# Four layers on eight cores: scores over all 128 rows, a decoding with matmuls, direct rows for the parts of keys and queries, and a new order

**Profiler page.** One profiled execution on the slowest core, in us unless ns is written; L12 is line 12 of the kernel. 1 busy time (PEld: TensorE's weight loads), 2 busy tenths in 40 slices (PEclk: granted clock), 3 DMA queues, 4 the chain that ended last, 5 costly groups with the idle time before them and its releaser, 6 DMA issues.

```text
span 557.2 us, 11266 instructions; the slowest of 8 cores (549.5 to 557.2 us)
## 1 busy us (share of the span) xinstructions
PE 513.6 (92%) x3951; PEld 343.0 (62%) x3952; DVE 383.2 (69%) x1137; ACT 315.7 (57%) x677; POOL 131.9 (24%) x194
## 2 busy tenths in 40 slices
PE   5889869988889999999989999999999999999995
PEld 5788756776455576478676555646657465644442
DVE  6978835569899971564589999867798878242121
ACT  4277624767788565335458776654467995522110
POOL 2134311462252040124024421422302010000000
PEclk9989997999899999999999999999999999999998
DMA  5940091267325003006576104006564240000000
GB/s 162 239 145 13 20 319 59 76 162 203 94 61 172 4 6 130 0 2 191 168 228 178 56 24 151 1 3 190 117 233 104 51 143 3 2 1 0 0 1 38
DMA packets 57689, 52.23 MB, mean 94 GB/s; under 512 B 17698, under 2 KB 47778, under 8 KB 57506
## 3 DMA queue, kind: packets, MB, share of 16 engines
q1 hardware_dynamic: 57634, 51.52, 31.2%
HBM read 40.52 MB, written 10.75 MB: 92 GB/s over the span
## 4 chain that ended last, share of the span: by engine, by line
PE 57%; DVE 13%; issue 9%; DMA 9%; ACT 6%; SPq 3%; POOL 2%; POOLq 0%; DVEq 0%; ACTq 0%
PE ps L1707 9%; PE ps L1815 9%; PE ps L1684 7%; PE ps L1718 4%; PE ps L1766 4%; DVE peaks L2467 3%; DMA bias_ys<-in_ffn_by 3%; DMA big<-in_fp_scales 3%; PE ps L1740 3%; PE ps L1775 3%; SPq L1374 2%; PE ps L1657 2%; PE ps L1830 2%; DMA scr_q<-qp 2%; PE ps L1555 2%
## 5 line engine op out<-in xcount | busy, mean ns | idle before, releaser
L2467 DVE TENSOR_REDUCE peaks<-ps 128x4 f32<-128x512 f32 (+2 forms) x208 | 135.2, 679 | 13.0 <-PE ps L1653 5.8
L2005 ACT ACTIVATE area<-ps 128x512 f32<-128x512 f32 x208 | 111.9, 614 | 28.3 <-PE ps L1684 26.4
L1684 PE MATMUL ps<-qt,kt 99*128 99x128 bf16 (+1 forms) x576 | 70.3, 244 | 3.6 <-ACT area L2005 2.7
L2235 POOL TENSOR_SCALAR_AFFINE_SELECT area<-area 128x512 f32<-128x512 f32 x64 | 40.5, 645 | 97.7 <-ACT area L2005 97.6
L1707 PE MATMUL ps<-area,vs 128*32 128x128 f32 (+1 forms) x1152 | 63.1, 330 | 0.3 <-ACT area L2005 0.3
L1684 PEld LDWEIGHTS ps<-qt,kt 99*128 99x128 bf16 x576 | 43.2, 98 | 31.3 <-ACT area L2005 10.4
L1837 PE MATMUL ps<-ident 128*128 128x128 f32 x358 | 52.5, 289 | 5.0 <-DMA ident<-in_ident 5.0
L1837 PEld LDWEIGHTS ps<-ident 128*128 128x128 f32 x358 | 47.3, 202 | 5.5 <-DMA ident<-in_ident 5.0
L1988 ACT ACTIVATE ps<-cbf 128x512 f32<-128x512 bf16 x64 | 38.5, 607 | 16.9 <-DVE peaks L2467 14.3
L1740 PE MATMUL ps<-xt,wp 128*128 128x256 f32 x176 | 42.9, 385 | 0.4 <-ACT xt L2023 0.2
L1707 PEld LDWEIGHTS ps<-area,vs 128*32 128x32 f32 x1152 | 27.9, 109 | 22.4 <-issue 8.5
(11 more groups left out here) (265 smaller groups left out, 957.5 us busy)
## 6 DMA issues: line engine op xcount, KB each, us to landing
qt<-scr_q SPq DMA_DIRECT2D x16, 384.0 KB, 3.7
big<-in_ffn_gu SPq DMA_DIRECT2D x10, 512.0 KB, 9.0
wp<-in_attn_w SPq DMA_DIRECT2D x3, 1536.0 KB, 9.9
big<-in_ffn_w SPq DMA_DIRECT2D x1, 3072.0 KB, 13.1
wd<-in_attn_w SPq DMA_DIRECT2D x3, 1024.0 KB, 5.7
scr_q<-qp SPq DMA_DIRECT2D x16, 192.0 KB, 2.4
kt<-scr_k SPq DMA_DIRECT2D x6, 384.0 KB, 4.0
scr_q<-qp SPq DMA_DIRECT2D x16, 128.0 KB, 2.6
```

Source lines behind the costliest of these rows:

```text
L1684: mm = pe.matmul(bank[:, at:at + width(n) - lo], kt[0:SROWS, attn_of(n) % 2, g % 8, key * P:(key + 1) * P], qt[0:SROWS, p % QSLOTS, GQ * ( ...
L2005: act.activation(probs[:, at * 512:(at + 1) * 512], bank_of("exp", g, i), ACT.Exp, scale=1.0 / 16 if attn_of(g // 8) == 1 else 0.25).then_ ...
L2235: pool.affine_select(block_, block_, [[0, GQ], [1, P]], ALU.is_ge, zero, base=0, channel_multiplier=-1).then_inc(made["cut"], 1)
L2467: dve.tensor_reduce(to, blocks, AX.X, ALU.max, negate=True).then_inc(made["negmax"], 1)
```

**Timings so far.**

| what | value |
| --- | --- |
| median of 3 runs (us) | 560.18 (558.25 to 581.3) |
| the profiled execution's own time (us) | 558.91 |
| its span on the slowest core, core 4 (us) | 557.2 |
| spans of the eight cores (us) | 549.5 to 557.2 |
| PE busy | 513.6 us, 92% |
| DVE, ACT, POOL busy | 383.2, 315.7, 131.9 us |
| granted TensorE clock of the cores, mean | 0.983 to 0.992 |

**Computes.**

```python
x = L0_attn_x
x = _layernorm(x + _L0_attn_ref(x, ...))      # a four-layer state-space model, width 64
x = _layernorm(x + _L0_ffn_ref(x, scales, q)) # a product with 4-bit weights
x = _layernorm(x + _L1_attn_ref(x, ...))      # causal attention, 32 heads of 16, rope
x = _layernorm(x + _L1_ffn_ref(x, ...))       # silu(x1) * x2, with biases
x = _layernorm(x + _L2_attn_ref(x, ...))
x = _layernorm(x + _L2_ffn_ref(x, ...))       # base product and two of eight experts
x = _layernorm(x + _L3_attn_ref(x, ...))
x = _layernorm(x + _L3_ffn_ref(x, ...))

# the 4-bit weights:
FP4_VALUES = [0, .5, 1, 1.5, 2, 3, 4, 6, -0, -.5, -1, -1.5, -2, -3, -4, -6]
w = (FP4_VALUES[q].reshape(O, I // 16, 16) * scales[:, :, None]).reshape(O, I).astype(bf16)
```

**Modification.** The exponent's scores contract over all 128 rows, of which the last 29 are cleared once. The codes become seven scaled Relu pieces in bf16 on ScalarE for each of four parts; TensorE adds them up by matmuls with plus or minus the identity, and VectorE multiplies the sum by the scales. The wait for codes is parted from that for the scales, and the small gate bias (bf1) is loaded at the start with a semaphore of its own instead of with the weights of the gated layer. The parts of keys, and of all queries but those of three chunks, are copied by SyncE straight into their rows of kt and qt; three slots hold parts where there were two. The planner's model of the clock is finer, the rule for filler follows it, and the offsets that set the order (SHIFTS) are new. The selections of the layers take two instructions instead of four.

```diff
-CODES = 8
+CODES = 4
+PIECES = ((0.5, 0.0, 1), (0.5, -2.0, 1), (1.0, -6.0, 1), (8.0, -56.0, -1), (5.5, -44.0, 1), (0.5, -6.0, -1), (1.0, -14.0, -1))
...
+PARTS, RESTS = 3, 2
+VIA_DRAM = (5, 6, 7)
+KEY_ROWS, QUERY_ROWS = ((0, 1, 2), (3, 4), (5,)), ((0, 3, 5), (1, 4), (2,))
-BUSY_BANK, BUSY_NS, MARGIN = 5, 223, 270
+BUSY_BANK, BUSY_NS, MARGINS = 5, 223, (0, 300)
...
-                while clock.ends(free["PE"], BUSY_NS) + MARGIN <= begin:
+                while free["PE"] + BUSY_NS / clock.rate(int(free["PE"] / clock.BIN + 1e-9)) + clock.margin(free["PE"]) <= begin:
...
-        qp = sb("qp", [P, 2, 3, S], BF16)
+        qp = sb("qp", [P, PARTS, 3, S], BF16)
...
-                load("ffn1", (wf1, ins["ffn1_w"].rearrange("(c p) n -> p c n", p=P)), (bf1[:], ins["ffn1_b"]),
+                load("ffn1", (wf1, ins["ffn1_w"].rearrange("(c p) n -> p c n", p=P)),
                      (bias_of["ffn1"], ins["ffn1_by"].broadcast_to((P, D))))
...
+            def part_to_rows(n, c, part):
+
+                slot, w = flow.slot[n, c], width_of(n, c)
...
+                for row in rows_of(c, part):
+                    sp.dma_start(to[HD * row:HD * (row + 1)], qp[:, slot, part, 0:w]).then_inc(landing, 16)
...
-            load("fp4", (codes, ins["fp4_codes"]))
+            load("codes", (codes, ins["fp4_codes"]))
             for c in range(DC):
-                load("fp4", (scl4[:, c * D:(c + 1) * D],
+                load("scales", (scl4[:, c * D:(c + 1) * D],
...
+            load("bias1", (bf1[:], ins["ffn1_b"]))
...
+            def add_piece(part, i):
+                pe.wait_ge(made["piece"], counted("piece", part, i))
...
+                mm = pe.matmul(bank_of("codesum", part), eyes[:, 0 if PIECES[i][2] > 0 else 1], slots[len(PIECES) * part + i],
+                               start=(i == 0), stop=(i == len(PIECES) - 1))
...
-                    mm = pe.matmul(bank[:, at:at + width(n) - lo], kt[0:SROWS, attn_of(n) % 2, g % 8, key * P:(key + 1) * P],
-                                   qt[0:SROWS, p % QSLOTS, GQ * (g % 2) + h_, lo:width(n)],
+                    mm = pe.matmul(bank[:, at:at + width(n) - lo], kt[:, attn_of(n) % 2, g % 8, key * P:(key + 1) * P],
+                                   qt[:, p % QSLOTS, GQ * (g % 2) + h_, lo:width(n)],
...
-                act.activation(codes.bitcast(F32)[:, cols], dq2[:, cols], ACT.Relu, bias=steps_at[:, 1:2])
-                act.activation(dq3[:, cols], dq2[:, cols], ACT.Relu, bias=steps_at[:, 2:3], scale=2.0
-                               ).then_inc(made["steps"], 1)
+                if i == 0:
+                    act.activation(to, of, ACT.Copy, scale=scale).then_inc(made["piece"], 1)
+                else:
+                    act.activation(to, of, ACT.Relu, bias=bias, scale=scale).then_inc(made["piece"], 1)
...
+                dve.wait_ge(made["codesum_full"], counted("codesum_full", part))
+                dve.wait_ge(weights["scales"], 64)
+                dve.tensor_tensor(wq.rearrange("p c n -> p (c n)")[:, cols], bank_of("codesum", part), scl4[:, cols], ALU.mult).then_inc(made["decode"], 1)
...
             def half_bias():
-                dve.wait_ge(weights["ffn1"], 48)
+                dve.wait_ge(weights["bias1"], 16)
                 dve.tensor_scalar(bf1h[:], bf1[:, 0, :], 0.5, None, ALU.mult).then_inc(made["half_bias"], 1)
```

More of the change, by code:

```diff
@@ L152, in arrived @@
     items += [("tab", m) for m in range(1, 10)] + [("outer", l, k) for l in range(NL) for k in range(3)]
-    return items + [("centre_out", k) for k in range(3)]
+    return items + [("clear_rows",)] + [("centre_out", k) for k in range(3)]
 def layer(l, q):
@@ L290 @@
 BY_BATCH = ("turn", "scan", "hq", "hs", "hr", "hx", "th", "ut", "mod", "hm", "f", "ft", "hd")
-OWN = ("offset", "stepped", "least", "first_part", "left", "second_part", "inverse", "spread", "turned", "gated", "gate_done", "turn", "scan",
+OWN = ("least", "first_part", "left", "second_part", "inverse", "spread", "turned", "gated", "gate_done", "turn", "scan",
        "sums", "squares", "moments", "outer", "cosine")
@@ L411, in pieces @@
     if kind in ("sel", "begin", "half_bias", "centre_in"):
-        return [("DVE", kind, (), {"sel": 650, "begin": 600, "half_bias": 77, "centre_in": 920}[kind])]
+        return [("DVE", kind, (), {"sel": 450, "begin": 600, "half_bias": 77, "centre_in": 920}[kind])]
     if kind == "centre_out":
         return [("DVE", kind, k, 790)]
+    if kind == "clear_rows":
+        return [("SP", "clear_rows", (), 100)]
+    if kind == "eyes":
+        return [("ACT", "eyes", (), 330)]
     if kind == "decode":
-        return [("ACT", "sign", k, 705), ("POOL", "signed", k, 740), ("DVE", "mag", k, 334), ("ACT", "steps", k, 801),
-                ("DVE", "offset", k, 335), ("DVE", "stepped", k, 334), ("DVE", "decode", k, 337)]
+        return [item for i in range(len(PIECES)) for item in (("ACT", "piece", k + (i,), 568 if i else 477), ("PE", "codesum", k + (i,), 222))
+                ] + [("DVE", "decode", k, 610)]
     if kind == "y":
@@ L437, in pieces @@
                 ("DVE", "rope", k, dve_ns(w)), ("ACT", "hi", k, act_ns(w) + 46), ("DVE", "rest", k, dve_ns(w)),
-                ("ACT", "mid", k, act_ns(w) + 46), ("POOL", "lo", k, pool_ns(w) - 55), ("SP", "cw", k, 1430)]
+                ("ACT", "mid", k, act_ns(w) + 46), ("POOL", "lo", k, pool_ns(w) - 55)] + (
+                    [("SP", "put", k + (part,), 480 * (3 - part)) for part in range(3)] if straight(*k) else [("SP", "cw", k, 1430)])
     if kind == "silu":
@@ L457 @@
 LAG = {"PE": 56, "DVE": 36, "ACT": 38, "POOL": 78, "SP": 60}
-SHARED = ("outer", "turn", "scan", "mod", "mag", "offset", "stepped", "decode", "rope", "rest", "ctn", "sums", "squares", "stats",
+SHARED = ("outer", "turn", "scan", "mod", "rope", "rest", "ctn", "sums", "squares", "stats",
           "first_part", "left", "second_part", "split", "spread", "xn", "xs", "fxn", "gate_done", "gated", "pick")
@@ L463, in shares_port, with straight, rows_of, landed @@
     return engine == "POOL" or engine == "DVE" and name in SHARED
-MOVES = {"load_ffn1": 9522, "cw": 1132, "shift_in": 34, "keys": 1092, "queries": 1092, "load_proj": 4369, "load_dense": 2913,
+MOVES = {"clear_rows": 2600, "put": 250, "load_ffn1": 13000, "cw": 1132, "shift_in": 34, "keys": 1092, "queries": 1092, "load_proj": 4369, "load_dense": 2913,
          "load_rope": 728, "load_experts": 5198, "load_dn": 4369, "load_gu": 2912, "store": 728}
 SETOUT, LANDING = {"cw": -600, "load_ffn1": -300, "load_gu": -300, "load_experts": -700}, 900
+def straight(n, c):
+    return c == CH - 1 or NPAIR * n + c not in VIA_DRAM
+def rows_of(c, part):
+    return (KEY_ROWS if c == CH - 1 else QUERY_ROWS)[part]
+def landed(n, c):
+    if c == CH - 1:
+        return 96 * attn_of(n)
+    p = NPAIR * n + c
+    return sum(96 if straight(*divmod(q, NPAIR)) else 16 for q in range(p % QSLOTS, p + 1, QSLOTS))
 def chunk_before(n, c):
@@ L495, in rope_table_of, with slot_free @@
     return min(attn_of(n), 2)
+def slot_free(p):
+    before = p - QSLOTS
+    return [("exp_full", (2 * before + 1, UNITS_EXP[before // NPAIR] - 1))] if before >= 0 else []
 def order_of(engine, name, k):
@@ L538, in order_of @@
         return [("win_in", ())]
+    if name == "eyes":
+        return []
     if name in ("sel", "centre_out"):
@@ L542, in order_of @@
         return [("out_in", ())]
+    if name == "clear_rows":
+        return [("outer", (NL - 1, 2))]
     if name == "half_bias":
-        return [("load_ffn1", ())]
+        return [("bias1_in", ())]
     if name == "f":
@@ L559, in order_of @@
         return [("qm_full", k)] + ([("summed", ("q",) + before)] if n else [("inh_full", (NB - 1,))])
[L560 to L567, removed]
+    if name == "piece":
+        return [("codes_in", ())]
+    if name == "codesum":
+        return [("piece", k), ("eyes", ())]
     if name == "decode":
-        return [("stepped", k), ("signed", k)]
+        return [("codesum_full", k), ("scales_in", ())]
     if name == "max":
@@ L720, in order_of @@
         return [("lo", k)]
-    if name == "keys":
-        return [("cw", (n, CH - 1))] + ([("exp_full", (15, UNITS_EXP[1] - 1))] if late(n) else [])
+    if name == "put":
+        free = []
+        if k[2] == 0 and k[1] == CH - 1:
+            free = [("exp_full", (15, UNITS_EXP[1] - 1))] if late(n) else []
+        elif k[2] == 0:
+            free = slot_free(NPAIR * n + k[1])
+        return [(("hi", "mid", "lo")[k[2]], k[:2])] + free
     if name == "queries":
-        before = [("exp_full", (2 * (n - QSLOTS) + 1, UNITS_EXP[(n - QSLOTS) // NPAIR] - 1))] if n >= QSLOTS else []
-        return [("cw", (n // NPAIR, n % NPAIR))] + before
+        return [("cw", (n // NPAIR, n % NPAIR))] + slot_free(n)
     if name == "load_proj":
@@ L759, in signals, with activity, rate @@
         return [(name, k + (j,)) for j in range(TJ)]
+    if name == "put":
+        if k[2] < 2:
+            return []
```

(154 more changed lines are left out.)

243 lines of the change are left out of this document (112 added, 131 removed), and 28 rows, old and new, of the table SHIFTS.

**Estimate beforehand.** A chain of waits was taken to bound the kernel up to about 142 us, TensorE's work from 263 us on. Gains of 14, 5, 6, 3 and 1 us took 29 us off 560: 531 us, between 519 and 545.

**Outcome.** The edit cost 1.1% of the run time.

The kernel with the change takes 565.68 us (median of four runs, 565.33 to 566.99) where the kernel before takes 560.44. The ratio is 1.0114 with an interval of 1.0071 to 1.0158: slower by about 1%, and not the 531 us that were forecast.

The account below looks back on a forecast made before the run.

Parts of the forecast that it names:

- The 128-row scores and the new filler rule: TensorE's granted clock: 128-row scores and the new filler rule raise it a little, for 1 us gained.
- Freeing VectorE's halving of the gate bias: First gated layer: the bias halving's 15.04 us wait for the 3 MB weight load goes, for 14 us gained.
- Decoding that waits for the codes alone and leaves VectorE: Front, 28 to 67 us: ScalarE starts on codes alone, VectorE loses some 11 us of work; 5 us gained.
- Parts copied straight into their rows, and a third slot for them: Parts' path through DRAM: direct rows and third slot gain 6 us before first attention, 3 us before second layer's.
- From 263 us on TensorE is at work, and its sum stays.: The rest of the kernel, from 263 us on: TensorE is at work and its sum stays, so no gain.
- a way to 563 us: Strongest way to slower: SyncE's six small transfers, four before, hold back scores; new order idles TensorE in attention: 563 us.

**Why the prediction was wrong.**

The forecast was 531 us, 29 us less than before; the kernel took 565.68 us, 1% more. The main cause is the granted clock. With the change two or three of the four pairs of cores (0 and 1, 2 and 3, and so on) had a mean clock near 0.94 in each run, in the profiled one 0.81 from about 97 to 253 us, and the slowest core set the time. In one execution a core with 0.81 ended at 563.5 us and one with the full clock at 543.7: 19.8 us. What brought it is that the cores of a pair ran the same dense work at nearly the same moment. When the odd cores alone were held up at the start, so that the first projections of a pair lay 5.7 to 6.7 us apart, with all other work as changed, all clocks were 0.985 or more and the kernel took 554.97 us. When all cores were held up by the same two copies, these projections lay 0.2 to 0.9 us apart, all eight cores had a mean of about 0.94 in the profiled run, and it took 570.42 us. Why the clock falls when a pair runs together is not shown. Point by point:

- **The 128-row scores and the new filler rule would raise the clock a little, by 1 us.** This is the step that failed worst. On cores that did not fall the clock did rise (0.998 for 0.984 in the mean of core 2), but those cores don't set the time. The forecast looked at one core and took its clock to depend on what that core does. Two cores with the same TensorE time up to 97 us (27.77 and 27.78 us of 30) got 0.81 and 1.00. The fall comes before the first of the 128-row scores at about 125 us, and with 99 rows put back it was there unchanged on one pair of the profiled run. The 128 rows took 244 ns a matmul, 99 rows 245.
- **Freeing VectorE's halving of the gate bias from the wait for the whole weight load would give 14 us.** The size was mis-read: 15.04 us was the transfer's time from issue to landing, as the chain shows it. VectorE's own idle time ahead of the halving was 4.0 us on the slowest core and 0.9 us on another. On the slowest core TensorE was busy for 1.70 of the 4.50 us up to 82.5 and then got 0.64 of the clock, in the mean, up to 92 us; with the early load of the bias as the only change it was 4.00 us and 1.00, and this core's first projection for the first attention came 9.1 us earlier. Over all cores it was 97.6 - 94.2 = 3.4 us, and in this execution, at full clock, the cores ended at 551.4 us in the mean, for 553.5 before: 2 us. The same kernel took 570 us or more in its five other runs, each with fallen pairs; with the odd cores held up at the start as well, it took 562.4 us, a ratio of 1.0015 to the kernel before, and no core fell. And the wait, whose end differed from core to core, had a use that no row of one core shows: with a wait of 7.6 us (on one core) for the same load put back into the changed kernel, all clocks were 0.987 or more and it took 554.85 us, 11 us less than the change as made. Whether the distance or the pause itself did that, this run doesn't part.
- **Decoding that waits for the codes alone and leaves VectorE would give 5 us, with about as much on ScalarE as before.** The decoding did start earlier (21.7 us for 29.2), though of the 14.75 us that were read as a wait for the load only 1.5 us were ScalarE's own idle time. The work did leave VectorE (31.68 to 24.25 us in the same 39 us), but the layers are a chain of short pieces on all engines, and ScalarE got more, 18.5 us for 15.3: a piece of 512 takes 634 to 723 ns, 28 times, and those pieces are 19% of the chain from 14 to 97 us (13.8, 3.0 and 2.6% by line). The first projection moved from 94.2 us with the early load of the bias alone to 92.3 us with all of the change: 2 us.
- **Parts copied straight into their rows, and a third slot for them, would give 6 us before the first attention and 3 us before the second layer's.** Right in kind and too small at first: on a core at full clock the first exponent's scores come 30.8 us after the first projection, for 42.4 us before. That is 11.6 us, with the new order in it; no run parted the two. The 3 us did not come: on the same core the second attention's first scores start 25.4 us after its first projection (229.2 to 254.7 us), for 25.7 before (240.7 to 266.4), and TensorE was busy there already, for 82.71 of the 83 us from 180 to 263 before.
- **From 263 us on TensorE is at work, and its sum stays.** At full clock this held: on core 2 the second attention's first projection came 11.5 us earlier, and the end 11.0 us (554.7 to 543.7). Between the front and there some gain was lost: the first exponent's scores came 18.5 us earlier (141.1 to 122.6 us). Over the whole span, TensorE's time without filler (transposes of the identity) rose from 515.6 - 54.0 = 461.6 to 507.9 - 41.5 = 466.4 us, with 8.5 us of decoding in it now; filler and idle time fell from 93.1 to 77.3 us. 15.8 less 4.8 is the 11.0. The 29 us forecast would have had to come out of those 93.

The forecast named a way to 563 us, near the time measured, but that was luck: it told of small transfers in SyncE's queue that hold back the scores and leave TensorE idle. The scores for the row maxima began at 107.3 us on core 2, for 118.3 before, and on the slowest core TensorE was busy for 151.89 of the 156 us at 0.81.

**What to carry to other kernels.**

Where a program runs on all cores, look at all cores' clocks and at how far apart they run the same stage: a wait whose end differs between cores may be what keeps them apart, and taking it out can cost more than it gives. Read a transfer's piece in the chain beside the idle time of the engine that waited: the piece is the transfer's length, the idle time is nearer to what can be won (here 15.04 us against 0.9 to 4.0 us; the first projections came 3.4 us earlier in the mean). And where TensorE's own work without filler is 83% of the span, bound any sum of gains by its filler and idle time.

**What the runs showed of the hardware.**

- A granted clock of 0.81, neither of the two usual levels (1.2 and 2.4 GHz, 0.50 and 1.00). In every run on record in which a core fell, the other core of its pair had nearly the same mean clock. Three windows of core 4 of the changed kernel (stretch, length, busy us of PE, PEld, DVE, ACT, POOL, clock, DMA share, GB/s):

```profile
94.00:96.00 2.00, 2.00 (x14) 1.82 (x13) 1.11 (x8) 1.01 (x3) 1.15 (x3) 1.00 0.34 129
96.00:98.00 2.00, 2.00 (x15) 1.92 (x15) 0.78 (x3) 1.98 (x4) 0.43 (x1) 0.84 0.00 0
98.00:100.00 2.00, 2.00 (x10) 1.68 (x9) 1.46 (x5) 1.35 (x4) 1.33 (x2) 0.81 0.26 66
```

- It came back to 1.00 with TensorE as busy as in the fall: 10.00 of 10 us from 240 to 250 at 0.81 and 10.00 of 10 from 260 to 270 at 1.00. What ends it stays open.
- A busy TensorE on all cores does not bring it by itself: the kernel before had all eight cores at 58.00 of 58 us from 180 to 238 at 1.00, and cores 2, 3, 6 and 7 of the changed kernel went through the same stages at full clock while 0, 1, 4 and 5 did not.
- It is not the changed kernel's alone. In 20 executions of the kernel before that were taken beside the experiments, two (578.65 and 607.01 us) had one and two pairs at means of 0.84 to 0.93. Those were not profiled, so how far apart their cores ran is not known.
- Of 156 us at 0.81, which is 0.19 x 156 = 29.6 us of TensorE, 19.8 us reached the end.
- How near two cores must run is not settled. Pairs that fell in a profiled run were 0.1 to 0.9 us apart at the first projection, pairs that did not 0.5 to 12.6 us. Cores 2 and 7 of the changed kernel reached it at 91.8 us like the fallen cores 0 and 4 and kept their clock; their partners came 2.6 and 1.3 us later. Each core's time counts from its own first instruction, so the true distance is not in the trace.
